# Weaving a kernel's setup into its first two passes, and moving the steps that prepare the experts' gates

## The chip, the core and the metric

The kernel runs on one core of a Trainium2 chip, in one launch. The metric is device time in microseconds, from the first to the last instruction with a little around them. The engines named below are PE (TensorE: matmuls), ACT (ScalarE), DVE (VectorE), POOL (GpSimd) and SP (SyncE, which issues the DMAs).

## The reference

An input of 32 x 256 tokens of width 128 goes through four residual blocks, each on a layer-normed input: `x += A(ln(x))`, `x += F(ln(x))`, `x += B(ln(x))`, `x += F(ln(x))`, where both F have the same weights.

- A is full attention over 256 tokens with 16 heads of 8. Its projections are "holographic": `resonance = x @ basis.T` to 32 harmonics, then `resonance @ (amp * cos(phase)).T`. The weights `amp * cos(phase)` are made in the kernel.
- B is windowed attention (8 heads of 16, windows of 32) with biases, a layer norm and a GELU feed-forward of 512.
- F is a mixture of 8 experts: `logits = x @ Wg + bg`, the two best experts, a softmax over the two, `relu(x @ W1[e] + b1[e]) @ W2[e] + b2[e]` weighted by the gate, a residual and a layer norm.

The products whose operands have to keep float32 accuracy are made of three single-pass products of rounded halves: `hi*hi + hi*lo + lo*hi`. So every such weight is split in the kernel into `w_hi` (rounded) and `w_lo` (the rest).

## The kernel before

**Tiles and passes.** 16 tiles of 512 tokens go through a pipeline of passes. A pass works on up to four tiles at once, in three lanes: the lane of A, the lane of B, and the lane of the experts (F1 and F2 by turns). Pass 0 holds only the stats and norm of A's first tile; pass 1 the rest of A for tile 0, the start of A for tile 1 and the gates of F1; by pass 3 all lanes run. Passes 0 to 4 are written out, pass 5 is a loop of 11 iterations, and the last ones are written out again.

**Order of the work.** The order of each engine's instructions inside a pass is planned on the host when the kernel is built (`lay_out`): a greedy list schedule takes, again and again, the step that can start first. Among steps that could start at the same time it takes the one with the smallest `since + PATIENCE[lane]`, where `since` is the time from which the step was ready: `PATIENCE = (0, 1, 16)` for A, B and the experts. So a step of the experts gives way to one of A that became ready up to 16 us later. Within a lane the order is fixed by hand, on every engine.

**The experts' lane.** For each expert e there are two halves c: `hidden` (PE product of e+1, ACT relu), `gate` (POOL multiplies the hidden rows by the gate row, which a DMA has spread over the partitions) and `expert_out` (PE product of e into `acc`). The gates of the next F are prepared while the other F's experts run; `RIDE` says ahead of which expert each of these steps stands: `stats`, `norm` (DVE, POOL), `turn` (PE transposes, ACT copies the high halves), `lo` (DVE: the low halves), `logits` (PE, then DVE looks for the two best), `route` (ACT exp of the gap, DVE), `gates` (PE transpose, DVE copy, SP writes the gates to DRAM and loads the rows back).

**Setup.** Before the first pass, SP issues 15 loads of weights and constants and then the first tile, `load(0)`. ACT copies all 4360 columns of split weights to `w_hi`, makes `bias2`, takes the sine of the phases (cosine by a shift) and makes the high halves of `wave`. DVE clears `bias_raw`, reduces the phases in 9 instructions, multiplies by the amplitudes, makes `w_lo`, the low halves of `bias2` and `wave`, clears six tiles, makes three casts, and then waits for all of it. PE waits on `weights_ready` for four marks before its first pass:

```python
            vec.wait_ge(weights_ready.sem, 4)      # DVE, ahead of every_pass
            pe.wait_ge(weights_ready.sem, 4)       # PE, ahead of every_pass
            every_pass(pe, "PE", {"turn": turn, "proj": proj, ...})
```

The raw weights lie in `scratch`, where A's attention later puts its probabilities (`score`, ACT). `every_pass` walks through the planned steps of an engine and calls the function of each step's name.

Of the kernel before, what the change touches and what calls it, by code (L numbers as in the profile page):

```python
# [17 lines left out]
P = 128  # L18
# [34 lines left out]
SPLIT_COLS = _at  # L53

# [83 lines left out]
PATIENCE = (0, 1, 16)  # L138
# [118 lines left out]
RIDE = {F2: {5: (("stats", 0,), ("norm", 0,),), 6: (("turn", 0,), ("lo", 0,),), 7: (("logits",), ("route",), ("gates",),)}, F1: {3: (("stats", 0,),), 5: (("norm", 0,), ("turn", 0,), ("lo", 0,), ("logits",),), 6: (("route",), ("gates",),)}}  # L257
# [242 lines left out]
def hybrid_kernel(nc, x, split_raw, wave_phase, wave_amp, direct_w, bias_rows, consts, out):  # L500
# [3 lines left out]
    with ExitStack() as ctx:  # L504
# [124 lines left out]

        raw_loaded = signal("raw_loaded")  # L630
        wave_loaded = signal("wave_loaded")
        rest_loaded = signal("rest_loaded")
        REST = 16 * 12
# [4 lines left out]
        wave_hi = signal("wave_hi")  # L638
        split_hi = signal("split_hi")
        bias_hi = signal("bias_hi")  # L640
# [37 lines left out]
        def every_pass(eng, engine, do):  # L678
# [12 lines left out]
            for n in range(LOOP + 1, len(PASSES)):  # L691
                one_pass(n, tiles + n - LOOP - 2)
# [22 lines left out]
        def _(sp):  # L715
            sp.sem_inc(x_out_free.sem, 16)
            past = CONST["mask"] + 2 * SPAN
            sp.dma_start(const[:, 0:P], consts[:, 0:P]).then_inc(rest_loaded.sem, 16)
            sp.dma_start(const[:, P:], consts[:, past:]).then_inc(rest_loaded.sem, 16)
# [5 lines left out]
            sp.dma_start(phase, wave_phase).then_inc(wave_loaded.sem, 16)  # L725
            sp.dma_start(amp, wave_amp).then_inc(wave_loaded.sem, 16)
            sp.dma_start(raw, split_raw).then_inc(raw_loaded.sem, 16)
            sp.dma_start(direct[:, :], direct_w).then_inc(rest_loaded.sem, 16)
# [3 lines left out]
            def load(first_token):  # L732
                src = x[bass.ds(first_token, TILE), :].rearrange("(j p) d -> p j d", p=P)
                sp.dma_start(x_in[:, :, :], src).then_inc(x_loaded.sem, 16)
# [41 lines left out]
            load(0)  # L776
# [5 lines left out]
        def _(pool):  # L782
            nc.gpsimd.memset(neg_half[:, :], -0.5).then_inc(neg_half_ready.sem, 1)
            pool.wait_ge(rest_loaded.sem, REST)
# [39 lines left out]
            every_pass(pool, "Pool", {"stats": stats, "norm": norm, "gate": gate})  # L824
# [3 lines left out]
        def _(act):  # L828

            act.wait_ge(raw_loaded.sem, 16)  # L830
            nc.scalar.activation(w_hi[:, :], raw, ACT.Copy).then_inc(split_hi.sem, 1)
            act.wait_ge(rest_loaded.sem, REST)
            nc.scalar.activation(bias2[:, :], bias_raw, ACT.Identity,
                                 scale=c_col("s_b")).then_inc(bias_hi.sem, 1)

            act.wait_ge(wave_angle.sem, 1)
            nc.scalar.activation(turns, phase, ACT.Sin).then_inc(wave_cos.sem, 1)
            act.wait_ge(wave_full.sem, 1)
            nc.scalar.activation(wave[:, :], amp, ACT.Identity, scale=c_col("s_w")).then_inc(wave_hi.sem, 1)
# [56 lines left out]
            def hidden(t, s, e, c):  # L896
                n = FC * e + c
                last = t.earlier(s, n, HID_SLOTS, EXPERTS * FC)
                if last:
# [7 lines left out]
                             "gelu": gelu, "route": route, "hidden": hidden})  # L907
# [3 lines left out]
        def _(vec):  # L911
# [10 lines left out]
            v.memset(bias_raw, 0.0).then_inc(bias_zeroed.sem, 1)  # L922
            vec.wait_ge(wave_loaded.sem, 32)
            setup(v.tensor_scalar(turns, phase, 0.5 / np.pi, 0.25, ALU.mult, ALU.add))
            setup(v.tensor_scalar(turns, turns, ROUND, None, ALU.add))
            setup(v.tensor_scalar(turns, turns, -ROUND, None, ALU.add))
            for part in TWO_PI:
                setup(v.scalar_tensor_tensor(phase, turns, -part, phase, ALU.mult, ALU.add))
            setup(v.tensor_scalar(phase, phase, float(np.float32(np.pi / 2)), PI_BELOW, ALU.add, ALU.min))
            v.tensor_scalar(phase, phase, -PI_BELOW, None, ALU.max).then_inc(wave_angle.sem, 1)  # L930

            vec.wait_ge(wave_cos.sem, 1)
            v.tensor_tensor(amp, amp, turns, ALU.mult).then_inc(wave_full.sem, 1)
            vec.wait_ge(split_hi.sem, 1)
            v.tensor_tensor(w_lo[:, :], raw, w_hi[:, :].bitcast(F32), ALU.subtract).then_inc(weights_ready.sem, 1)
            vec.wait_ge(bias_hi.sem, 1)
            v.scalar_tensor_tensor(bias2[:, :], bias_raw, c_col("a_b"),
                                   bias2[:, :].bitcast(F32), ALU.mult, ALU.add).then_inc(weights_ready.sem, 1)
            vec.wait_ge(wave_hi.sem, 1)
            v.scalar_tensor_tensor(wave[:, :], amp, c_col("a_w"), wave[:, :].bitcast(F32),  # L940
# [530 lines left out]
```

## Time and profile before

| what | us |
|---|---|
| median of 3 runs (2373.41 to 2375.15) | 2373.62 |
| the profiled execution, its own time | 2373.22 |
| its span, first to last instruction | 2371.4 |
| PE busy | 2090.9 (88%) |
| DVE busy | 1443.0 (61%) |
| ACT busy | 1100.6 (46%) |
| POOL busy | 874.5 (37%) |
| first instruction of the first pass (A's stats on DVE) | 41.27 |
| first matmul | 45.45 |

A row of the timeline gives the start, the duration, the engine, the line, what is written and read with shape and type, and the count of merged instructions; in square brackets stands how long the engine was idle just before, and who ended that.

### The profile page before, as it was taken

How to read it: one execution, taken by the hardware profiler on the slowest of the kernel's cores; microseconds unless marked ns; L12 is line 12 of the kernel's file. 1: busy time of each engine (PE TensorE's matmuls, PEld its weight loads, DVE VectorE, ACT ScalarE, POOL GpSimd, SP SyncE). 2: the span in 40 equal slices, each digit the busy share in tenths (PEclk: the TensorE clock that was granted, in tenths of full speed). 3: DMA queues.
4: the chain of work that ended last, by engine and by line, in shares of the span. 5: the costliest groups of instructions: out<-in, count | busy, mean ns of one | idle time of the engine just before them, and what ended most of it. 6: DMA issues, size and time to landing. Idle time of an engine off the chain costs nothing.

```text
span 2371.4 us, 47178 instructions
## 1 busy us (share of the span) xinstructions
PE 2090.9 (88%) x17952; PEld 1696.0 (72%) x17952; DVE 1443.0 (61%) x3558; ACT 1100.6 (46%) x1447; POOL 874.5 (37%) x709
## 2 busy tenths in 40 slices
PE   1677999999899898999989899898989999999876
PEld 1455777777777777777777677777767777777765
DVE  5446666667566565756656576675657656665441
ACT  2333645536354453635445364454535445453332
POOL 0031334344343433434343343444433343433523
PEclk9888999999999998999999999999999999999987
DMA  2010111101101110101110110111110111110101
GB/s 107 1 41 5 37 41 41 41 28 41 33 23 41 42 41 25 40 19 41 41 42 32 33 35 25 42 41 34 36 37 19 41 42 41 40 33 29 54 5 41
DMA packets 57512, 85.15 MB, mean 36 GB/s; under 512 B 5986, under 2 KB 24034, under 8 KB 57060
## 3 DMA queue, kind: packets, MB, share of 16 engines
q1 hardware_dynamic: 57316, 82.14, 11.1%
q8 instruction: 172, 2.82, 0.5%
q14 instruction: 24, 0.20, 0.0%
HBM read 77.40 MB, written 4.72 MB: 35 GB/s over the span
## 4 chain that ended last, share of the span: by engine, by line
PE 65%; DVE 20%; issue 9%; DMA 3%; ACT 2%; POOL 1%; SPq 0%; DVEq 0%; POOLq 0%; ACTq 0%
PE acc L1371 16%; PE one L1160 16%; PE bank L1251 9%; PE bank L1160 6%; PE one L1166 6%; PE one L1290 4%; PE bank L1256 3%; PE one L1329 2%; DMA x_in<-x_dram 2%; DVE B_sum L1009 2%; DVE q_st_A L1046 1%; DVE shift_A L1056 1%; PE bank L1223 1%; DVE F_stats L991 1%; PE acc L1363 1%
## 5 line engine op out<-in xcount | busy, mean ns | idle before, releaser
L821 POOL TENSOR_TENSOR scratch<-scratch,gate_rows 128x512 f32<-128x512 f32 x512 | 661.3, 1300 | 932.3 <-ACT scratch L903 721.3
L1371 PE MATMUL acc<-direct,scratch 128*128 128x128 f32 x4096 | 571.4, 284 | 5.0 <-POOL scratch L821 5.0
L1371 PEld LDWEIGHTS acc<-direct,scratch 128*128 128x128 f32 x4096 | 530.2, 195 | 58.4 <-POOL scratch L821 7.6
L903 ACT ACTIVATE scratch<-one,direct 128x512 f32<-128x512 f32 x512 | 351.4, 687 | 470.4 <-PE one L1160 467.6
L874 ACT ACTIVATE scratch<-bank 128x1024 f32<-128x1024 f32 (+1 forms) x384 | 348.5, 919 | 242.6 <-PE bank L1251 131.0
L1056 DVE TENSOR_REDUCE shift_A<-bank 128x4 f32<-128x1024 f32 x256 | 310.1, 1222 | 132.1 <-PE bank L1251 131.9
L1160 PE MATMUL one<-F_hi,w_hi 128*128 128x512 f32 x512 | 249.0, 486 | 5.7 <-DVE q_st_B L1062 5.7
L857 ACT ACTIVATE signed_hi<-bank,const 128x1024 fp32r<-128x1024 f32 (+1 forms) x176 | 185.2, 1070 | 146.1 <-PE bank L1223 81.7
L1160 PE MATMUL one<-F_lo,w_hi 128*128 128x512 f32 x512 | 207.7, 406 | 0.0
L1160 PE MATMUL one<-F_hi,w_lo 128*128 128x512 f32 x512 | 207.6, 405 | 0.0
L1256 PE MATMUL bank<-mask_bf,pick_bf 64*128 64x160 bf16 x2048 | 151.7, 241 | 0.0
L793 POOL TENSOR_TENSOR F_rstd<-F_var,neg_half 128x4 f32<-128x4 f32 x64 | 65.1, 1016 | 230.3 <-DVE F_var L1001 230.3
L1056 DVE TENSOR_REDUCE shift_B<-bank 128x4 f32<-128x640 f32 x128 | 103.0, 822 | 76.6 <-PE bank L1256 76.6
L1251 PE MATMUL bank<-k_st_A,q_st_A 32*128 32x256 f32 x1024 | 124.3, 337 | 13.1 <-DVE shift_A L1056 9.6
L1290 PE MATMUL one<-scratch,values_A 128*32 128x256 f32 x2048 | 132.7, 396 | 0.3 <-ACT scratch L874 0.3
L1160 PEld LDWEIGHTS one<-F_hi,w_hi 128*128 128x128 f32 x512 | 101.9, 199 | 32.1 <-DVE q_st_B L1062 9.9
L1251 PEld LDWEIGHTS bank<-k_st_A,q_st_A 32*128 32x128 f32 x1024 | 73.8, 189 | 69.4 <-issue 33.6
L1251 PE MATMUL bank<-k_st_B,q_st_B 64*128 64x160 f32 x512 | 81.2, 341 | 42.2 <-DVE k_st_B L1046 40.8
L1160 PEld LDWEIGHTS one<-F_lo,w_hi 128*128 128x128 f32 x512 | 99.6, 195 | 24.3
L1251 PE MATMUL bank<-q_st_A,k_st_A 32*128 32x256 f32 x1024 | 109.8, 308 | 5.8 <-DVE q_st_A L1062 4.1
L1160 PEld LDWEIGHTS one<-F_hi,w_lo 128*128 128x128 f32 x512 | 101.2, 198 | 3.4
L793 POOL TENSOR_TENSOR A_rstd<-A_var,neg_half 128x4 f32<-128x4 f32 x16 | 16.3, 1017 | 225.3 <-DVE A_var L1001 225.3
(176 smaller groups left out, 3599.3 us busy)
## 6 DMA issues: line engine op xcount, KB each, us to landing
gate_rows<-gates_far_F SPq DMA_DIRECT2D x256, 256.0 KB, 3.4
x_in<-x_dram SPq DMA_DIRECT2D x16, 256.0 KB, 3.3
out<-F_resid SPq DMA_DIRECT2D x16, 256.0 KB, 2.4
scratch<-split_raw_dram SPq DMA_DIRECT2D x1, 2180.0 KB, 10.2
gates_far_F<-gates_t SPq DMA_DIRECT2D x128, 4.0 KB
direct<-direct_dram SPq DMA_DIRECT2D x1, 1946.0 KB
scratch<-wave_phase_dram SPq DMA_DIRECT2D x1, 640.0 KB, 4.2
scratch<-wave_amp_dram SPq DMA_DIRECT2D x1, 640.0 KB, 5.1
```

Of the source, the lines that this page charges most:

```text
L793: nc.gpsimd.tensor_tensor(lane_of[s].rstd[:, :], lane_of[s].var[:, :], neg_half[:, :], ALU.pow).then_inc(sig[s, "rstd_ready"].sem, 1)
L821: nc.gpsimd.tensor_tensor(slot, slot, gate_rows[:, e % GATE_SLOTS, :], ALU.mult).then_inc(sig[s, "hid_gated"].sem, 1)
L857: nc.scalar.activation(signed(t, s, n), proj_bank(t, s, n), ACT.Identity, scale=c_col("s_" + kind), **kw).then_inc(sig[s, "proj_hi"].sem, 1)
L874: nc.scalar.activation(probs_of[s][:, at:at + 2, 0:n], bank[:, t.slots["score", s, q, g], :, 0:n], ACT.Exp, scale=float(DH[s]) ** -0.5).th ...
L903: nc.scalar.activation(hid[:, n % HID_SLOTS, :], one_bank(t, "hidden", s, e, c), ACT.Relu, bias=d_col("b1", at=n)).then_inc(sig[s, "hid_re ...
L1056: v.tensor_reduce(dst[:, at:at + 2, :, 3 * DH[s]], src, AX_X, ALU.max, negate=True).then_inc(sig[s, "max_taken"].sem, 1)
L1160: last = mm(dst, a if tokens is None else b, b if tokens is None else a, start=(i == 0), stop=close and i == 2)
L1166: last = nc.tensor.transpose(dst[:, block_tokens(j)], src(j), ident)
L1251: last = mm(room[:, i, cols], stay[rows, c, block_tokens(2 * seq + blk)], move[rows, c, window(s, seq, blk)], start=True, stop=(s == A))
L1256: last = mm(room[:, i, cols], pick_bf[rows, half, :], mask_bf[rows, half, blk, :], start=False, stop=(half == 1))
L1290: last = mm(ot[VCOL * i:VCOL * (i + 1), window(s, seq, blk)], v_of[s][:, 2 * seq + blk, first:first + VCOL], probs_of[s][:, at, blk * SPAN ...
L1371: last = mm(by_block(acc[:, :])[:, j, :], hid[:, n % HID_SLOTS, block_tokens(j)], d_col("w2", DIM, n * DIM), start=False, stop=(n == FC * ...
```

## The change

Three things are changed. No operation of the reference is left out or done in another way.

1. **Setup woven in.** `every_pass` takes a table `setup` and calls an entry of it ahead of the named step (or ahead of a pass, where the key is a number) in passes 0 and 1. Each engine's setup is cut in parts and put in there. The single marks that stood for everything are replaced by marks by part (`ident_loaded`, `phase_loaded`, `basis_loaded`, `amp_loaded`, `consts_loaded`, `raw_loaded`; `basis_ready`, `wave_ready`, `split_ready`, `cleared`). The split weights are loaded and split in two parts, the 512 columns of the basis and the other 3848. SP issues the first tile's load first. Clearing of seven tiles and the `w_lo` of the 3848 columns move from DVE to POOL.
2. **`PATIENCE`** of the experts' lane: 16 becomes 8.
3. **`RIDE`**: at F1's experts, `lo` of F2 moves from 6 to 7. At F2's experts, F1's `stats` move from 3 to 4, `lo` and `logits` from 5 to 6.

The planner's numbers and the walk through the steps:

```diff
-PATIENCE = (0, 1, 16)
+PATIENCE = (0, 1, 8)
-RIDE = {F2: {5: (("stats", 0,), ("norm", 0,),), 6: (("turn", 0,), ("lo", 0,),), 7: (("logits",), ("route",), ("gates",),)}, F1: {3: (("stats", 0,),), 5: (("norm", 0,), ("turn", 0,), ("lo", 0,), ("logits",),), 6: (("route",), ("gates",),)}}
+RIDE = {F2: {5: (("stats", 0,), ("norm", 0,),), 6: (("turn", 0,),), 7: (("lo", 0,), ("logits",), ("route",), ("gates",),)}, F1: {4: (("stats", 0,),), 5: (("norm", 0,), ("turn", 0,),), 6: (("lo", 0,), ("logits",), ("route",), ("gates",),)}}
...
                     name, s, *args = step
+                    if n < 2 and step in setup:
+                        setup[step]()
...
             for n in range(LOOP):
+                if n in setup:
+                    setup[n]()
                 one_pass(n, n - 1)
```

SP's loads, in their new order (the eight of `pick_raw` and `mask_raw` and the one of the bias rows follow):

```diff
+            load(0)
+            sp.dma_start(const[:, 0:P], consts[:, 0:P]).then_inc(ident_loaded.sem, 16)
+            sp.dma_start(phase, wave_phase).then_inc(phase_loaded.sem, 16)
+            sp.dma_start(raw[:, 0:BASIS], split_raw[:, 0:BASIS]).then_inc(basis_loaded.sem, 16)
+            sp.dma_start(amp, wave_amp).then_inc(amp_loaded.sem, 16)
+            sp.dma_start(const[:, P:], consts[:, past:]).then_inc(consts_loaded.sem, 16)
+            sp.dma_start(raw[:, BASIS:], split_raw[:, BASIS:]).then_inc(raw_loaded.sem, 16)
+            sp.dma_start(direct[:, :], direct_w).then_inc(rest_loaded.sem, 16)
```

POOL:

```diff
-            pool.wait_ge(rest_loaded.sem, REST)
+            nc.gpsimd.memset(bias_raw, 0.0).then_inc(bias_zeroed.sem, 1)
...
+            def clear():
+                for dst, value in ((v_of[A][:], 1.0), (shift_of[A][:], 0.0), (shift_of[B][:], 0.0), (v_of[B][:], 1.0),
+                                   (gates_of[F1][:], 0.0), (ones2[:, :].bitcast(F32), 1.0)):
+                    nc.gpsimd.memset(dst, value).then_inc(cleared.sem, 1)
+                pool.wait_ge(split_hi.sem, 1)
+                nc.gpsimd.tensor_tensor(w_lo[:, BASIS:], raw[:, BASIS:], w_hi[:, BASIS:].bitcast(F32),
+                                        ALU.subtract).then_inc(split_ready.sem, 1)
+                pool.wait_ge(rest_loaded.sem, REST)
+            every_pass(pool, "Pool", {"stats": stats, "norm": norm, "gate": gate}, {1: clear})
```

ACT:

```diff
+            def split_basis():
+                act.wait_ge(basis_loaded.sem, 16)
+                nc.scalar.activation(w_hi[:, 0:BASIS], raw[:, 0:BASIS], ACT.Copy).then_inc(basis_hi.sem, 1)
+            def consts_seen():
+                act.wait_ge(consts_loaded.sem, 16)
+            def make_wave():
+                act.wait_ge(wave_angle.sem, 1)
+                nc.scalar.activation(turns, phase, ACT.Sin).then_inc(wave_cos.sem, 1)
+                act.wait_ge(wave_full.sem, 1)
+                nc.scalar.activation(wave[:, :], amp, ACT.Identity, scale=c_col("s_w")).then_inc(wave_hi.sem, 1)
+                act.wait_ge(raw_loaded.sem, 16)
+                nc.scalar.activation(w_hi[:, BASIS:], raw[:, BASIS:], ACT.Copy).then_inc(split_hi.sem, 1)
...
+            def raw_free():
+                act.wait_ge(split_ready.sem, 1)
...
+                       {("turn", A, 0): split_basis, ("proj", A, 0): consts_seen, ("proj", A, 2): make_wave,
+                        ("project_v", A): values_cleared, ("score", A, 0, 0): raw_free, ("o_copy", A, 2): split_bias})
```

DVE:

```diff
+            def wave_turns():
+                vec.wait_ge(phase_loaded.sem, 16)
+                setup(v.tensor_scalar(turns, phase, 0.5 / np.pi, 0.25, ALU.mult, ALU.add))
+                setup(v.tensor_scalar(turns, turns, ROUND, None, ALU.add))
+                setup(v.tensor_scalar(turns, turns, -ROUND, None, ALU.add))
...
+            def wave_angles():
+                for part in TWO_PI:
+                    setup(v.scalar_tensor_tensor(phase, turns, -part, phase, ALU.mult, ALU.add))
+                vec.wait_ge(basis_hi.sem, 1)
+                v.tensor_tensor(w_lo[:, 0:BASIS], raw[:, 0:BASIS], w_hi[:, 0:BASIS].bitcast(F32),
+                                ALU.subtract).then_inc(basis_ready.sem, 1)
+            def wave_bounds():
+                setup(v.tensor_scalar(phase, phase, float(np.float32(np.pi / 2)), PI_BELOW, ALU.add, ALU.min))
+                v.tensor_scalar(phase, phase, -PI_BELOW, None, ALU.max).then_inc(wave_angle.sem, 1)
+                vec.wait_ge(consts_loaded.sem, 16)
+            def make_wave():
+                vec.wait_ge(wave_cos.sem, 1)
+                vec.wait_ge(amp_loaded.sem, 16)
+                v.tensor_tensor(amp, amp, turns, ALU.mult).then_inc(wave_full.sem, 1)
+                vec.wait_ge(wave_hi.sem, 1)
+                v.scalar_tensor_tensor(wave[:, :], amp, c_col("a_w"), wave[:, :].bitcast(F32),
+                                       ALU.mult, ALU.add).then_inc(wave_ready.sem, 1)
+                vec.wait_ge(cleared.sem, 6)
...
+                       {("norm", A, 0): wave_turns_once, ("lo", A, 0): wave_angles, ("stack", A, 0): wave_bounds,
+                        ("stack", A, 2): make_wave, ("o_turn", A, 3): make_bias, 2: all_ready})
```

PE:

```diff
-            pe.wait_ge(weights_ready.sem, 4)
...
+                       {("turn", A, 0): ident_there, ("proj", A, 0): basis_there, ("proj", A, 2): wave_there,
+                        ("turn", F1, 0): all_there, 2: all_there})
```

On DVE, `make_bias` makes the low halves of `bias2` and the three casts, and `wave_turns_once` calls `wave_turns` in pass 0 alone. On ACT, `split_bias` makes the high halves of `bias2`. `all_there` waits for `weights_ready` (4 marks), `split_ready` and `cleared`.

## Rows read from the trace of the kernel before

**Rows 1.** Windows of two passes: us; busy PE, PEld, DVE, ACT, POOL; clock; DMA
```profile
468.56:603.00 134.44, 127.95 (x1123) 103.96 (x1123) 87.27 (x222) 67.92 (x91) 54.52 (x44) 0.97 0.12 37
742.80:882.33 139.53, 127.33 (x1123) 103.62 (x1123) 89.70 (x221) 67.92 (x91) 54.65 (x44) 0.98 0.11 35
```

**Rows 2.** Timeline of the setup: DVE, ACT and SP
```profile
0.83 0.40 SPq L718 DMA_DIRECT2D const<-consts_dram  x1
12.56 0.83 DVE L924 TENSOR_SCALAR gate_rows<-scratch 128x1280 f32<-128x1280 f32 x1 [10.47 <-DMA scratch<-wave_amp_dram]
15.14 4.54 DVE L928 SCALAR_TENSOR_TENSOR scratch<-gate_rows,scratch 128x1280 f32<-128x1280 f32 x3
18.10 3.84 ACT L831 ACTIVATE w_hi<-scratch 128x4360 fp32r<-128x4360 f32 x1 [16.07 <-DMA scratch<-split_raw_dram]
24.36 1.28 ACT L837 ACT_TABLE_LOAD   x1
26.95 1.49 DVE L933 TENSOR_TENSOR scratch<-scratch,gate_rows 128x1280 f32<-128x1280 f32 x1 [5.55 <-ACT gate_rows L837]
28.48 1.36 ACT L839 ACTIVATE wave<-scratch,const 128x1280 fp32r<-128x1280 f32 x1 [1.56 <-DVE scratch L933]
34.30 1.54 DVE L940 SCALAR_TENSOR_TENSOR wave<-scratch,const,wave 128x1280 fp32r<-128x1280 f32 x1
36.79 0.91 DVE L946 MEMSET shift_B<- 128x1024 f32 x1 [0.28 <-DVE shift_A L946]
```

**Rows 3.** Timeline of the first tile's start in A, DVE, PE and ACT
```profile
41.27 0.87 DVE L991 BATCH_NORM_STATS2 A_stats<-x_in 128x6 f32<-128x128 f32 x4
44.20 1.11 DVE L1009 TENSOR_SCALAR A_y<-x_in,A_mean,A_rstd 128x128 f32<-128x128 f32 x4 [1.23 <-POOL A_rstd L793]
47.21 0.69 DVE L1034 TENSOR_TENSOR A_lo<-one,A_hi 128x512 fp32r<-128x512 f32 x1 [1.90 <-ACT A_hi L844]
47.95 0.79 PE L1160 MATMUL bank<-A_hi,w_hi 128*128 128x512 f32 x1 [1.41 <-DVE A_lo L1034]
52.20 0.69 ACT L857 ACTIVATE signed_hi<-bank,const 128x512 fp32r<-128x512 f32 x1 [0.17 <-PE bank L1160]
53.49 2.04 PE L1218 MATMUL bank<-reson,wave 128*128 128x512 f32 x4 [1.33 <-DVE reson L1046]
54.72 2.21 ACT L857 ACTIVATE signed_hi<-bank,const 128x1024 fp32r<-128x1024 f32 x2 [1.84 <-PE bank L1218]
70.48 1.02 ACT L874 ACTIVATE scratch<-bank 128x1024 f32<-128x1024 f32 x1 [7.82 <-PE bank L1251]
```

**Rows 4.** DMA issues (page): KB each, median us from issue to landing
```profile
x_in<-x_dram SPq DMA_DIRECT2D x16, 256.0 KB, 3.3
scratch<-wave_phase_dram SPq DMA_DIRECT2D x1, 640.0 KB, 4.2
```

**Rows 5.** POOL's multiply of 512 columns among the costliest groups of the page
```profile
L821 POOL TENSOR_TENSOR scratch<-scratch,gate_rows 128x512 f32<-128x512 f32 x512 | 661.3, 1300 | 932.3 <-ACT scratch L903 721.3
```

**Rows 6.** Timeline of DVE: a norm during which POOL runs three multiplies
```profile
756.40 3.74 DVE L1009 TENSOR_SCALAR F_y<-x,F_mean,F_rstd 128x128 f32<-128x128 f32 x4
```

**Rows 7.** Timeline of pass 1: ACT ahead of `o_copy` 2, DVE ahead of `o_turn` 3
```profile
106.68 0.60 ACT L882 ACTIVATE ot_sb<-one 128x512 f32<-128x512 f32 x1 [4.58 <-PE one L1290]
113.69 0.26 DVE L1074 RECIPROCAL rden_A<-one 128x16 f32<-128x16 f32 x1 [4.76 <-PE one L1166]
```

**Rows 8.** What PE waited for, whole span: us in total, times, longest
```profile
PE bank L1251 <- DVE k_st_B L1046: 40.8, 14, 3.4
PE one L1352 <- DVE gates L1132: 38.7, 31, 3.0
```

**Rows 9.** Timeline of one loop iteration: F1's gates, B's last step, F2's gates
```profile
782.12 0.33 PE L1352 MATMUL one<-const,gates 128*128 128x128 f32 x1 [1.73 <-DVE gates L1132]
785.59 0.69 DVE L1034 TENSOR_TENSOR B_lo<-one,B_hi 128x512 fp32r<-128x512 f32 x1 [1.95 <-ACT B_hi L844]
851.00 0.33 PE L1352 MATMUL one<-const,gates 128*128 128x128 f32 x1 [0.37 <-DVE gates L1132]
```

More of the change, by code:

```diff
@@ L638, in hybrid_kernel @@
         wave_hi = signal("wave_hi")
+        basis_hi = signal("basis_hi")
+        basis_ready = signal("basis_ready")
+        wave_ready = signal("wave_ready")
         split_hi = signal("split_hi")
+        cleared = signal("cleared")
+        split_ready = signal("split_ready")
         bias_hi = signal("bias_hi")
@@ L676, in hybrid_kernel, with every_pass @@
         before = {F1: A, B: F1, F2: B}
-        def every_pass(eng, engine, do):
+        def every_pass(eng, engine, do, setup={}):
             def one_pass(n, t):
@@ L841, in turn, with split_bias @@
+            def raw_free():
+                act.wait_ge(split_ready.sem, 1)
+            def split_bias():
+                act.wait_ge(rest_loaded.sem, REST)
+                nc.scalar.activation(bias2[:, :], bias_raw, ACT.Identity,
+                                     scale=c_col("s_b")).then_inc(bias_hi.sem, 1)
             def turn(t, s, n):
@@ L919, in setup @@
                 vec.wait_ge(setup_step.sem, steps[0])
[L922 to L940, printed above, removed]
-                                   ALU.mult, ALU.add).then_inc(weights_ready.sem, 1)
-            vec.wait_ge(weights_ready.sem, 3)
-            for dst, value in ((shift_of[A], 0.0), (shift_of[B], 0.0), (v_of[A], 1.0), (v_of[B], 1.0),
-                               (gates_of[F1], 0.0)):
-                setup(v.memset(dst[:], value))
@@ new lines, in wave_turns_once @@
+            def wave_turns_once():
+                if steps[0] == 0:
+                    wave_turns()
+            def wave_angles():
[8 more added lines that the diff above has]
+                vec.wait_ge(consts_loaded.sem, 16)
@@ L955, in _, with all_ready @@
+            def all_ready():
+                vec.wait_ge(weights_ready.sem, 4)
+                vec.wait_ge(wave_ready.sem, 1)
             taken = {A: 0, B: 0, F1: 0, F2: 0}
@@ L1147, in _ @@
                              "max": row_max, "shift": shift, "o_turn": o_turn, "attn_out": attn_out,
-                             "gelu_out": gelu_out, "logits": route_logits, "route": route, "gates": gates_copy, "total": total})
+                             "gelu_out": gelu_out, "logits": route_logits, "route": route, "gates": gates_copy, "total": total},
+                       {("norm", A, 0): wave_turns_once, ("lo", A, 0): wave_angles, ("stack", A, 0): wave_bounds,
+                        ("stack", A, 2): make_wave, ("o_turn", A, 3): make_bias, 2: all_ready})
         @block.tensor
@@ L1374, in expert_out, with ident_there, basis_there, wave_there @@
                 last.then_inc(sig[s, "out_mm"].sem, 1)
-            pe.wait_ge(weights_ready.sem, 4)
+            def ident_there():
+                pe.wait_ge(ident_loaded.sem, 16)
+            def basis_there():
+                pe.wait_ge(basis_ready.sem, 1)
+            def wave_there():
+                pe.wait_ge(wave_ready.sem, 1)
+            def all_there():
+                pe.wait_ge(weights_ready.sem, 4)
+                pe.wait_ge(split_ready.sem, 1)
+                pe.wait_ge(cleared.sem, 6)
             every_pass(pe, "PE", {"turn": turn, "proj": proj, "project_v": project_v, "max": max_scores, "shift": shift,
```

55 lines of the change are left out of this document (24 added, 31 removed).

## The prediction

> **What bounds the kernel now.** I read the table of busy time by stage first. In a pass with all lanes PE is busy 127.95 of 134.44 us, while DVE, the next, is at 87 (the first line, a written-out pass) [rows 1]. So the passes are PE's, and all that a better order can win there is PE's idle time, 6.5 us a pass. The loop's iteration is 139.53 us with the same busy time: some 5 us more per turn of the loop, in front of its first PE instruction. The change doesn't touch that.
>
> Second, the timeline of the start. It is the one stretch where PE doesn't set the time: its first projection starts at 47.95 [rows 3], and up to 41.27 there is only setup. DVE waits for the amplitudes' load until 12.56, and ACT for the raw weights until 18.10, because their loads stand behind ten small ones in SP's queue [rows 2]. Then DVE and ACT work in turns until `wave` is done at 34.30 + 1.54, DVE clears and casts, and only then reads the first tile.
>
> Third, PE's waits in the passes. The two largest that come back in each pass are the one for B's stacked keys (40.8 us in 14), and the one of the gates' transpose for DVE (38.7 us in 31, the longest 3.0) [rows 8]. The latter differ: for F1's gates 1.73 us, for F2's 0.37 [rows 9]; in 13 passes F1's wait is 1.73 to 1.79.
>
> **The change part by part: setup.** I lay the new start out from the old durations. SP's first slot is at 0.83 [rows 2]; the first tile's load now stands there and lands 3.3 us later [rows 4]: stats at 4.1. From stats to the reciprocal deviation on POOL it takes 44.20 - 1.23 - 41.27 = 1.7 us [rows 3]: 5.9. The phases' load is third in the queue, issued near 1.7, landing after 4.2 us [rows 4]: 5.9 too. DVE now makes three operations on the phases, 15.14 - 12.56 = 2.6 us [rows 2], which cover POOL's 1.23: 8.5. Norm 1.1 [rows 3]: 9.6. Then the three reductions of angles, 4.5 us [rows 2], which cover the transposes and ACT's copy (47.21 - 45.31 = 1.9) [rows 3] and the split of the basis: 14.1. Then `w_lo` of 512 columns and `lo`, 0.7 each by the same operation of that size [rows 3]: 15.5. With some 0.1 for hand-overs PE starts its first projection at 15.6, against 47.95: 32.3 us earlier.
>
> From here something is given back, as `wave` isn't ready. The two bounds on DVE (1.7 us, at 0.83 each [rows 2]) hide in the 4.25 us until ACT's second high half, which ends at 52.20 + 0.69 [rows 3], 4.9 after the projection's start: 20.5. Behind it ACT loads the sine's table, 1.28, and takes the sine: together 26.95 - 24.36 = 2.6. DVE's product 1.5, ACT's high halves 1.4, DVE's low halves 1.5 [rows 2]: 27.5. PE's second projections, 53.49 before [rows 3], start there. ACT meanwhile copies the other 3848 columns, 3.84 x 3848/4360 = 3.4 us [rows 2], from 26.0 to 29.4; the next high halves, due 1.2 us after PE's start [rows 3] at 28.7, wait 0.7 for it. So the point at 54.72 [rows 3] comes at 29.5: 25.2 us saved, if nothing else gets in the way.
>
> What does: POOL now clears six tiles, 3448 columns, from the moment that its deviation is done (6.9), while DVE runs its norm. A norm beside three POOL multiplies took 3.74 us [rows 6] in place of 1.11 [rows 3]: 2.6 more beside 3 x 1.3 = 3.9 us of POOL [rows 5], or 0.7 per us beside it. The trace has no large clear on POOL. By DVE's (0.91 per 1024 columns [rows 2]) they take 3.1 us, to 10.0; the norm, from 8.5, is beside 1.5 of that: 1.1 more. By POOL's multiply (1300 ns per 512 columns [rows 5]) it is 8.8 us, and each of the norm's four instructions can stand behind one clear of some 575 columns, 1.46 us: 5.8 more. Below, nothing. I take 1.1: a clear reads nothing, so it is nearer to DVE's clear than to a multiply of two sources. That leaves **24.1 saved, ends 19.4 and 25.2**.
>
> The Trainium skill ("SBUF — State Buffer", section "SBUF: two separate sides") says the same more sharply: DVE and POOL share a port pair by an exclusive lock, and the one that comes second is blocked for the other's whole instruction. The trace agrees, at 2.6 us lost to three multiplies of 1.3 [rows 5, 6]. By the rule alone, with clears as slow as multiplies, the setup would save the lower end.
>
> Edits that I cost at nothing, with their cover:
> - POOL's subtraction of 3848 columns, 1300 ns x 3848/512 = 9.8 us [rows 5], runs from 29.5 to 39.3. ACT's first exp of A waits for it (`raw_free`); it would come at 70.48 - 24.1 = 46.4 [rows 3]. Cover 7 us; behind that wait stand all of ACT's exps and PE's values. If POOL were at half speed the wait would cost 2.7.
> - `split_bias` (about 1.3 us) on ACT falls in its wait of 4.58 ahead of `o_copy` 2; `make_bias`, some 2.4 us, in DVE's 4.76 ahead of `o_turn` 3 [rows 7]. Without cover both would cost that.
> - SP's queue: the same bytes in another order. Its last load waits for POOL's clear of the bias rows, done at most 2.9 us after the start [rows 5], before that load's turn. The first tile no longer stands behind the weights. PE's `all_there` and DVE's `all_ready` come after all of this.
>
> **The planner's number and the rides.** No instruction is added or removed. Experts' steps that have been ready for over 8 us now go ahead of A's and B's, so the experts' lane runs some us earlier against the others; the rides move back by one expert, which keeps them near the same time. For F1 `logits`, `route` and `gates` now stand at one expert, as they do for F2. Before, an expert's steps lay between `logits` and `route`, and ACT's small exp stood behind the relu of that expert. So the nearest row for F1's wait is F2's 0.37; the gain would be 1.36 x 13 = 17.7. Against that, F1's gates fall into the time when A's tile is done and only B's end is left to fill PE; with nothing at all beside it the wait is 3.0 [rows 8], 1.25 x 13 = 16 worse. I take half of the gain, 8.9, as what is pulled into the wait is missing a little later.
> For the rest of the new order the trace shows no value. The wait for B's keys (40.8 us in 14) follows DVE's wait for the next tile's load and stays wherever B stands then. From the rest of the 6.5 us at most 2 a pass could go, besides the gates. I take zero.
>
> The sum, against the profiled execution's 2373.2 (its span is 2371.4; the median of the runs is 0.4 above it): 2373.2 - 24.1 - 8.9 = **2340.2**.
>
> **The rivals.**
> - *The setup alone.* The gates' wait moves with the rides, and nothing is won in the passes: 2373.2 - 24.1 = 2349, and with POOL's clears in the way and the gates 3.0, up to 2373.2 - 19.4 + 16 = 2370. For it: PE is short of other work just there, as it still waits 1.73 for F1's gates and 0.37 for F2's [rows 9].
> - *The order wins more.* Experts ahead mean that F1 ends sooner, B starts sooner, and less of B lies alone behind A. With the full 1.36 and 1 us more in 13 passes: 2373.2 - 24.1 - 30.7 = 2318.
> - *Slower: B's end bare.* Today the experts' last products fill PE from F1's gates at 782.45 until B's last step ends at 786.28 [rows 9]. If the experts are through by then, B's chain stands alone ahead of the loop's turn: up to 3.8 us a pass, x 13 = 50, so 2373.2 - 24.1 + 50 = 2399. From 1.85 us a pass on the kernel is slower than before. Against it: the planner still takes whichever step can start first, so B's steps go ahead of the experts' when they're ready less than 7 us later.
> - *The setup doesn't come off.* If the sine path or a load is later by what it gained, a saving of 8 remains: 2365.
>
> **How the numbers follow.** Forecast, setup and some of the gates' wait (2330 to 2346): 0.42. Setup alone (2346 to 2362): 0.27. More from the order (2314 to 2330): 0.18. Bare end, slower: 0.08. Setup mostly lost: 0.05. The range from 2316 to 2362 leaves out the last two and the tails of the third. A measurement of this kernel can tell about 0.2%, 4.7 us, from no change. Faster by more takes in the first three and half of the last: 0.89; within 0.2%: 0.03; slower: 0.08.
>
> **What would show it.** Right: the first projection near 16.7 and the second group near 28.6; a gap in PE of some 6 us between them, ended by DVE's `wave`; the first exp near 46 and not released by POOL; A's first residual sum 24 us earlier. F1's gates' wait under 1 us, and PE idle of a written-out pass near 5.8 in place of 6.5. Wrong: ACT's first exp released by POOL's subtraction; a norm of over 3 us in the first tile; PE idle in the passes above 6.5, above all just ahead of the loop's turn.

## The result and the profile after the change

The changed kernel takes **2298.87 us** (median of 4 runs, 2292.42 to 2299.73) against 2374.39 for the kernel before beside it: ratio 0.9675, 95% interval 0.9656 to 0.9694. The forecast was 2340.2 with a range from 2316 to 2362. The direction was right, the gain was twice the forecast's, and the time lies 17 us below the range.

PE does the same work in 73.9 us less of span (2371.4 to 2297.5). PE's busy time goes from 2090.9 to 2087.4, so 70.4 of the 73.9 us were idle time of PE.

Windows of the kernel after, cut at A's residual sums: the start, passes 2 and 3, the pass that answers to the first of [rows 1], and the ten passes with a turn of the loop. Columns as in [rows 1].

```profile
0.00:98.15 98.15, 49.57 (x324) 30.28 (x324) 52.64 (x67) 38.50 (x38) 13.78 (x14) 0.72 0.18 65
98.15:199.39 101.24, 80.50 (x591) 60.23 (x591) 56.07 (x129) 43.61 (x54) 28.17 (x23) 0.85 0.07 24
199.39:315.33 115.94, 107.50 (x964) 85.13 (x965) 77.66 (x201) 58.37 (x78) 41.58 (x34) 0.94 0.12 38
446.58:575.04 128.46, 124.81 (x1123) 101.88 (x1123) 86.28 (x221) 67.84 (x91) 54.49 (x44) 1.00 0.11 38
575.04:1934.03 1358.99, 1285.20 (x11221) 1053.23 (x11221) 865.05 (x2210) 677.60 (x901) 547.42 (x440) 0.96 0.11 36
```

The same windows of the kernel before; the fourth is the first of [rows 1].

```profile
0.00:120.15 120.15, 50.35 (x324) 30.89 (x324) 58.64 (x73) 38.73 (x37) 1.32 (x6) 0.91 0.14 53
120.15:220.52 100.37, 79.61 (x591) 60.47 (x591) 56.06 (x129) 43.53 (x54) 28.18 (x23) 0.86 0.09 25
220.52:334.91 114.39, 106.27 (x975) 84.77 (x976) 78.24 (x201) 60.16 (x80) 42.91 (x35) 0.97 0.12 38
603.00:2005.86 1402.86, 1289.90 (x11221) 1052.41 (x11221) 890.81 (x2211) 679.28 (x901) 547.33 (x440) 0.97 0.12 35
```

The start gives 120.15 - 98.15 = 22.0 us. The ten turns give 43.9, of which 39.2 are PE's idle time (1402.86 - 1289.90 = 113.0 before, 1358.99 - 1285.20 = 73.8 after), so 3.9 us of idle a pass. Passes 2 and 3 give back 2.4, and mostly not by idle time: in pass 3 PE is busy for 1.2 us more on 11 matmuls fewer, at a granted clock of 0.94 in place of 0.97. What is left, 10.4, comes from the other passes; the first window of [rows 1], for one, falls from 134.44 to 128.46, with idle 6.5 to 3.65 and the clock 0.97 to 1.00.

What PE waited for in the kernel after, whole span: us in total, times, longest.

```profile
PE bank L1308 <- DVE k_st_B L1101: 25.8, 13, 2.5
PE one L1223 <- issue: 25.0, 10, 2.8
PE one L1217 <- issue: 16.2, 10, 2.3
PE one L1409 <- DVE gates L1187: 14.6, 18, 3.0
```

And three rows of the same view of the kernel before that stood in no group.

```profile
PE one L1160 <- DVE q_st_B L1062: 5.7, 13, 0.4
PE bank L1251 <- DVE q_st_B L1062: 5.4, 7, 0.9
PE one L1166 <- issue: 38.4, 10, 4.3
```

Against [rows 8] the wait for the gates falls by 24.1 (F1's is gone, 18 waits are left of 31), the one for B's keys by 15.0, and the two for B's queries, 11.1, are gone. These make 50.2 us. The waits called "issue", at the turn of the loop, stay: 38.4 and a second row of 5.2 before, 25.0 and 16.2 after.

Timelines of the start of the kernel after: DVE, POOL, PE and ACT.

```profile
6.65 0.65 POOL L843 MEMSET values_A<- 128x668 f32 x1
...
9.29 0.52 POOL L843 MEMSET ones<- 128x512 f32 x1
...
7.14 3.35 DVE L966 TENSOR_SCALAR gate_rows<-scratch 128x1280 f32<-128x1280 f32 x1 [1.61 <-DMA scratch<-wave_phase_dram]
10.53 0.83 DVE L967 TENSOR_SCALAR gate_rows<-gate_rows 128x1280 f32<-128x1280 f32 x1
12.25 1.11 DVE L1064 TENSOR_SCALAR A_y<-x_in,A_mean,A_rstd 128x128 f32<-128x128 f32 x4
19.29 0.76 PE L1217 MATMUL bank<-A_hi,w_hi 128*128 128x512 f32 x1 [4.69 <-DVE A_lo L1089]
31.33 2.08 PE L1275 MATMUL bank<-reson,wave 128*128 128x512 f32 x4 [7.87 <-DVE wave L991]
32.90 2.19 ACT L897 ACTIVATE signed_hi<-bank,const 128x1024 fp32r<-128x1024 f32 x2
33.07 8.36 POOL L845 TENSOR_TENSOR w_lo<-scratch,w_hi 128x3848 fp32r<-128x3848 f32 x1 [23.26 <-ACT w_hi L868]
48.76 1.28 ACT L914 ACT_TABLE_LOAD   x1 [9.18 <-PE bank L1308]
```

The point at 54.72 in [rows 3] comes at 32.90. The first exp comes behind a table load that PE released, 7.3 us after POOL's subtraction ended at 41.43: that cover held. POOL's clears came too, but hit another operation than the forecast said: DVE's first one on the phases took 3.35 us where the next, the same on the same number of columns, took 0.83. It ended at 10.49, behind the last of six clears in a row; the norm, at 12.25, wasn't touched.

### The profile page after: what moved, and what is told of

Read it like the earlier page. It is cut to its first block, busy times and chain, and to the rows that moved or that the text cites. A ratio compares the mean times of both kernels' runs of the same rounds, so it can differ in the third digit from the quotient of the medians.

```text
span 2297.5 us, 47147 instructions
## 1 busy us (share of the span) xinstructions
PE 2087.4 (91%) x17952; PEld 1697.9 (74%) x17952; DVE 1407.4 (61%) x3551; ACT 1098.3 (48%) x1448; POOL 886.7 (39%) x717
## 3 DMA queue, kind: packets, MB, share of 16 engines
q1 hardware_dynamic: 57460, 82.14, 11.1%
## 4 chain that ended last, share of the span: by engine, by line
PE 70%; DVE 16%; issue 8%; DMA 2%; ACT 2%; POOL 1%; SPq 0%; DVEq 0%; POOLq 0%; ACTq 0%
PE one L1217 17%; PE acc L1428 17%; PE bank L1308 10%; PE one L1223 6%; PE bank L1217 6%; PE one L1347 5%; PE bank L1313 3%; PE one L1386 2%; DMA x_in<-x_dram 2%; DVE B_sum L1064 2%; DVE q_st_A L1101 2%; DVE shift_A L1111 1%; PE bank L1280 1%; PE acc L1420 1%; DVE F_stats L1046 1%
## 5 line engine op out<-in xcount | busy, mean ns | idle before, releaser
L1308 PE MATMUL bank<-k_st_B,q_st_B 64*128 64x160 f32 x512 | 78.3, 332 | 27.0 <-DVE k_st_B L1101 25.8
L1308 PEld LDWEIGHTS bank<-q_st_A,k_st_A 32*128 32x128 f32 x1024 | 75.2, 190 | 34.2 <-DVE q_st_A L1117 11.1
```

The source lines that it names most:

```text
L1308: last = mm(room[:, i, cols], stay[rows, c, block_tokens(2 * seq + blk)], move[rows, c, window(s, seq, blk)], start=True, stop=(s == A))
```

## Experiments

After this result the theory was: the setup and the order are two separate gains, and the order's comes from PE's idle time in every pass, for F1's gates, for B's keys and for B's queries. The rivals: one half of the order does it alone; or the start's gain is what shifts the passes; and for what idle time remains, that the wait for B's keys is the next tile's load, against its being the order's too.

A short form is used below: *the number* is the planner's patience with the experts' lane (16 before, 8 after), *the rides* are the places of the gates' steps, *the order* is both.

### The setup alone

```diff
-PATIENCE = (0, 1, 8)
+PATIENCE = (0, 1, 16)
# and RIDE as before; all else of the changed kernel
```

> The woven setup with the old planner number (16) and the old rides. Theory (the parts add up): the first residual sum of A comes 22.0 us earlier, as in the changed kernel, and every pass behind it is as before, so 2374.4 - 22 = 2352 us, and F1's gates wait 1.73 us again in each pass. Rival (the passes gain because they start from another point in the plan or in time, whatever the order): over a third of the 52 us that the passes gained shows here too, so below 2335.

Measured: 2358.52 us against 2375.15, ratio 0.9933 (0.9911 to 0.9955), so 16.6 us. Windows of passes 2 and 3:

```profile
98.20:199.66 101.46, 80.92 (x591) 61.13 (x591) 56.07 (x130) 43.63 (x54) 28.18 (x23) 0.84 0.08 24
199.66:317.02 117.36, 109.63 (x975) 87.47 (x976) 78.26 (x201) 60.17 (x80) 42.99 (x35) 0.94 0.12 37
```

The first residual sum is as early as in the changed kernel, 98.20. But these two passes take 4.1 us longer than before, with PE busy for 4.7 more on the same instructions: the granted clock is 0.84 and 0.94 where it was 0.86 and 0.97. Pass 4 adds 2.4. So in this profile 22 us came off the start and 6.5 of them were given back by PE's clock in the passes behind it. That isn't a fixed price of a shorter start. With the new order, passes 2 to 4 take 346.27 us behind the old setup (the order alone, below), 348.43 in the changed kernel and 347.05 with POOL's clears early, whose start is the shortest of the three.

### The order alone, and each half of it

```diff
 # the kernel before, three times:
-PATIENCE = (0, 1, 16)
+PATIENCE = (0, 1, 8)        # the number alone; the order alone
-RIDE = ... F1: {3: stats, 5: norm turn lo logits, 6: route gates}
+RIDE = ... F1: {4: stats, 5: norm turn, 6: lo logits route gates}   # the rides alone; the order alone
```

> Number and rides new, setup as before. Theory (the parts add up): 2374.4 - 75.5 + 22 = 2321 us, with the loop's iteration at 135.9 us as in the changed kernel. Rival (the gain of the passes needs the new start): over 2340.

> The kernel before with the planner's 8 in place of 16, old rides, old setup. Theory (the planner's number and the rides belong together): with the experts earlier and the rides not moved, F1's stats ride at an expert that now comes before A's residual sum, so the lane waits for A and part of the gain is lost: -10 to -35 us, 2340 to 2364. Rival A (the number alone does it): 2374.4 - 52 = 2322. Rival B (the rides alone do it): 2374, within 5.

> The kernel before with the new rides alone. Theory (they belong together): F1's logits now stand right before its gates, late in a lane that runs as late as before, with only B's end beside them, so the gates' wait grows from 1.73 towards the 3.0 that it is where nothing stands beside it: 2374 to 2390. Rival A (the number alone does it): 2374, within 5. Rival B (the rides alone do it): the gates' wait falls to 0.4 and the time to about 2322.

Measured: the order alone 2317.54, ratio 0.9759 (0.9738 to 0.9780), 57.6 us faster. The number alone 2475.49, ratio 1.0412 (1.0378 to 1.0445), 100 us **slower**. The rides alone 2376.18, ratio 0.9999 (0.9985 to 1.0014), no change. With the setup alone the order alone makes 16.6 + 57.6 = 74.2 of the 75.5 measured: the setup and the order add up, but the order's two halves don't. Neither is worth anything without the other. None of the expectations had the number alone slower than before, and with the rides alone the gates' wait fell where the theory had it grow.

The rides alone do take the gates' wait down, from 38.7 to 27.9, but PE then stands for ACT's copy of B's sum (0.7 before). In the ten turns PE is idle for 9.8 us less than before and busy for 13.5 more, at a granted clock of 0.95 in place of 0.97. Waits of PE in that run:

```profile
PE one L1352 <- DVE gates L1132: 27.9, 31, 3.0
PE one L1166 <- ACT B_sum L882: 10.9, 14, 0.8
```

With the number alone PE waited 44.8 us in 21 for POOL's multiplies. Its ten turns take 84.3 us more than before, 31.9 of it idle time of PE and 52.3 busy time, at a granted clock of 0.93. Timelines of POOL and PE behind A's residual sum at 1060.97:

```profile
1066.49 1.02 POOL L793 TENSOR_TENSOR A_rstd<-A_var,neg_half 128x4 f32<-128x4 f32 x1 [6.35 <-DVE A_var L1001]
1068.10 1.07 POOL L793 TENSOR_TENSOR F_rstd<-F_var,neg_half 128x4 f32<-128x4 f32 x1 [0.59 <-DVE F_var L1001]
1069.14 1.26 POOL L821 TENSOR_TENSOR scratch<-scratch,gate_rows 128x512 f32<-128x512 f32 x1
1070.46 2.08 PE L1371 MATMUL acc<-direct,scratch 128*128 128x128 f32 x8 [3.52 <-POOL scratch L821]
```

POOL's queue is in order. F1's deviation rides ahead of a gate multiply, waits for A's residual and the statistics, and the multiply that PE needs stands behind it.

### One ride at a time

```diff
 # the kernel before with the number at 8, and
-RIDE = ... F1: {3: (("stats", 0,),), ...
+RIDE = ... F1: {4: (("stats", 0,),), ...      # the first run: this ride alone
# the second run: all of F1's new rides, F2's old; the third: F2's new ride alone
```

> The kernel before, with the planner's number at 8 and one single ride moved: F1's first statistics from its expert 3 to expert 4; the other rides and the setup are those of before. With the number alone (2475 us) POOL's reciprocal deviation of F1 stood ahead of three gate multiplies and waited for A's residual, and PE waited for POOL (44.8 us in 21 waits). Theory: this one ride is what the number needs. The waits of PE for POOL go, and the time falls to 2317 to 2330 us, next to the kernel with the whole new order and the old setup (2317.5); F1's gates stay where they were, so at most the gates' part (some 0.9 us a pass, 11 us) is missing. Rival: the rides of lo, logits, route and gates matter as much. Then the time stays above 2350 us, with the waits for POOL gone but the experts' lane held up elsewhere.

> The kernel before (its old setup) with the planner's number at 8 and the new rides of F1 alone (statistics at expert 4, lo and logits beside route and gates at expert 6); F2's lo stays at expert 6. Moving F1's statistics alone changed nothing (2478 us). Theory: F1's lo and logits are what the number lacks. With them one expert early, PE, ACT and DVE do F1's chain ahead of A's own start, and A's first operations and B's keys wait. Then this kernel is within 10 us of the one with all new rides (2317.5). Rival: F2's lo is what is lacking; then it stays above 2420 us.

> The kernel before (its old setup) with the planner's number at 8 and the new ride of F2 alone (lo at expert 7 in place of 6); F1's rides stay as before. By the theory that F1's lo and logits are what the number lacks it stays near 2475 us, the time of the number alone. By the rival it falls to within 10 us of 2317.5. If both kernels lie between, the two lanes share it.

Measured: F1's statistics alone 2478.2, ratio 1.0445 (1.0417 to 1.0474): the theory fell. F1's rides 2312.35, ratio 0.9733 (0.9702 to 0.9764), which is all of the order's gain. F2's ride alone 2478.52, ratio 1.0431 (1.0392 to 1.0470), nothing. The first and the second of these kernels differ in F1's `lo` and `logits` alone, so these are what the number lacks. Whether both have to move, and whether they do it without the ride of the statistics, wasn't run.

The first of these runs shows why a wait that goes is not yet a gain. PE's waits for POOL did fall, from 44.8 to 8.3, but the time stayed. What PE waited for in it:

```profile
PE one L1166 <- DVE shift_A L1056: 45.6, 32, 2.0
```

Timelines of DVE and PE in the same run, some 45 us ahead of the residual sum at 1211.35:

```profile
1166.44 0.19 DVE L1101 TENSOR_TENSOR logits<-one,direct 128x32 f32<-128x32 f32 x1 [0.43 <-PE one L1160]
...
1167.80 1.21 DVE L1056 TENSOR_REDUCE shift_A<-bank 128x4 f32<-128x1024 f32 x1
1169.06 1.12 PE L1166 MATMUL one<-const,shift_A 128*128 128x128 f32 x4 [1.99 <-DVE shift_A L1056]
```

The window behind that wait:

```profile
1169.00:1173.00 4.00, 3.94 (x32) 2.08 (x36) 1.77 (x11) 0.00 (x0) 0.00 (x0) 0.50 0.02 4
```

F2's logits and its search for the two best experts, 1.4 us of small operations on DVE, stand in front of the maximum that A's next scores need; PE waits 2 us for it, and the next 4 us it runs at half clock. In this run the logits' products of F2 begin 46.4 us ahead of A's next residual sum (1164.90 and 1211.35), in the kernels before and after 36.4: F2's steps have slid into A's maxima. They have in the other two slow kernels of these runs too (some 45 us, with the number alone and with F2's ride), and not in the two that gain, F1's rides and the order alone (36.2 and 36.4). The ten turns of this run take 75.1 us more than those of the kernel before, 36.6 of it idle time of PE and 38.5 busy time, at a granted clock of 0.95 in place of 0.97. So about half of the loss is PE's clock and not a wait. That the slide causes all of it is argued from where the steps stand; no run holds F2's steps in place with the rest as it is.

### The clears at the start of POOL's program

```diff
 nc.gpsimd.memset(bias_raw, 0.0).then_inc(bias_zeroed.sem, 1)
+for dst, value in (six clears): nc.gpsimd.memset(dst, value).then_inc(cleared.sem, 1)
 ...
 def clear():
-    for dst, value in (six clears): ...
```

> The changed kernel, with POOL's six clears of the setup moved from behind its first reciprocal deviation to the start of its program, ahead of DVE's first instruction on the phases. In the changed kernel DVE's first operation on the phases took 3.35 us beside six clears of 3.44 us in a row, where it took 0.83 alone. Theory: DVE's operation was held by the clears; it comes back to 0.83, the first projection starts some 2.5 us earlier (16.8 in place of 19.3), and A's first residual sum comes at some 95.6 in place of 98.15. Rival: the operation was slow as it waited for its data or its engine, and stays near 3.3; nothing moves. In either case the passes don't change, and the whole time falls by 0 to 3 us (2296 to 2299), which a comparison can hardly tell; the reading is the start's timeline.

Measured: 2298.9, ratio 0.9685 (0.9663 to 0.9707), which the changed kernel's 0.9675 can't be told from. Timelines of the start, DVE and PE:

```profile
6.56 0.83 DVE L966 TENSOR_SCALAR gate_rows<-scratch 128x1280 f32<-128x1280 f32 x1 [0.98 <-DMA scratch<-wave_phase_dram]
16.18 0.76 PE L1217 MATMUL bank<-A_hi,w_hi 128*128 128x512 f32 x1 [4.69 <-DVE A_lo L1089]
28.02 2.07 PE L1275 MATMUL bank<-reson,wave 128*128 128x512 f32 x4 [8.05 <-DVE wave L991]
```

The operation is back at 0.83, so POOL's clears were what held it; the first residual sum comes at 95.49, 2.7 us earlier. The median of the whole time doesn't show it.

### The next tile's input loaded ahead

In the kernel before and after, DVE stands for the next tile's load behind A's residual sum, and B's queries and keys stand behind DVE. Timelines of DVE and PE of the kernel after, one turn of the loop:

```profile
1122.15 0.69 DVE L1140 TENSOR_TENSOR x<-one,x_in 128x512 f32<-128x512 f32 x1 [1.48 <-PE one L1367]
1126.17 0.87 DVE L1046 BATCH_NORM_STATS2 A_stats<-x_in 128x6 f32<-128x128 f32 x4 [3.33 <-DMA x_in<-x_dram]
1129.01 1.27 DVE L1101 SCALAR_TENSOR_TENSOR k_st_B<-bank,const,signed_hi 128x1024 fp32r<-128x1024 f32 x1
1127.25 1.05 PE L1428 MATMUL acc<-direct,scratch 128*128 128x128 f32 x8
1130.42 0.34 PE L1308 MATMUL bank<-k_st_B,q_st_B 64*128 64x160 f32 x2 [2.11 <-DVE k_st_B L1101]
```

The edit, on the kernel after, on the kernel before, and on the kernel after with the clears moved as well:

```diff
+x_next = probs_of[A][:, GROUPS - 1, :].rearrange("p (j d) -> p j d", j=J)   # free behind A's last values
 # SP, from A's residual sum to A's last o_copy:
-sp.wait_ge(sig[A, "x_ready"].sem, sig[A, "x_ready"].at(t, 1))
+sp.wait_ge(sig[A, "pv_done"].sem, sig[A, "pv_done"].at(t, NSEQ * QUADS[A]))
 # ACT, at the norm of A:
+nc.scalar.activation(x_in[:, :, :], x_next, ACT.Copy).then_inc(x_copied.sem, 1)
```

DVE's statistics and norm of A read `x_next` itself; only the residual sum waits for ACT's copy.

> The changed kernel, with the next tile's input loaded ahead: SP issues the load behind A's last values, into a part of A's scores that is free by then, and ACT copies it to its place in A's next pass. One copy of 512 columns by ACT a pass is added; no work is left out. In the changed kernel DVE stands some 3 us ahead of A's statistics, until the load that is issued behind A's residual has landed, and PE waits 2.3 to 3.0 us a pass for B's stacked keys behind that. Theory: PE's wait for B's keys (25.8 us in 13) is that load, and goes; an iteration of the loop becomes 2 to 5 us shorter (136 to some 132), and the whole time 2240 to 2275 us. Rival: behind that wait stands another one at the same place (DVE's work ahead of B's keys, which only begins earlier), or the experts have no steps to fill in; then it stays within 10 us of 2299.

> The kernel before with the next tile's input loaded ahead, as in the run of that edit on the changed kernel, which took 42 us off it. In the kernel before, PE waits 2.8 to 3.4 us a pass for B's stacked keys (40.8 us in 14), and in a pass without a turn of the loop runs 7 us at half clock behind it. Theory: that wait is the load's alone; it goes and the time falls by 45 to 65 us, to 2310 to 2330. Rival: without the wait PE runs into the next thing that is late, B's queries (0.86 us a pass) and the gates (1.73), which grow; then 15 to 40 us, to 2335 to 2360.

> The changed kernel with both edits: the clears at the start of POOL's program, and the next tile's input loaded ahead. Theory: the two lie in different stretches and add up: 0 to 3 us below the kernel that only loads ahead. Rival: the earlier first residual makes the second and third pass longer by as much, as the first 22 us of the new setup lost 5 there; then the two are the same within 1 us.

Measured: on the kernel after 2256.63, ratio to the kernel before 0.9500 (0.9479 to 0.9520), 42.2 us below the changed kernel. On the kernel before 2322.36, ratio 0.9774 (0.9755 to 0.9793), 55.1 us. With the clears 2254.31, ratio 0.9494 (0.9473 to 0.9515). The last is **44.6 us below the changed kernel**, and the lowest median here; from the first it can't be told apart.

Of the run on the kernel after, DVE's and PE's timelines at the same place, and the window of its ten turns:

```profile
1098.84 0.69 DVE L1158 TENSOR_TENSOR x<-one,x_in 128x512 f32<-128x512 f32 x1 [1.55 <-PE one L1385]
1099.45 0.67 DVE L1063 BATCH_NORM_STATS2 A_stats<-scratch 128x6 f32<-128x128 f32 x3
1102.28 1.28 DVE L1118 SCALAR_TENSOR_TENSOR k_st_B<-bank,const,signed_hi 128x1024 fp32r<-128x1024 f32 x1
1104.86 0.34 PE L1326 MATMUL bank<-k_st_B,q_st_B 64*128 64x160 f32 x2
```

```profile
567.23:1897.66 1330.43, 1272.18 (x11221) 1042.67 (x11220) 868.00 (x2210) 683.35 (x911) 548.12 (x440) 0.97 0.12 37
```

DVE goes on at once, and PE has no wait there any more. The ten turns are 28.6 us shorter (1358.99 to 1330.43). Only 15.5 of it is idle time (73.8 to 58.3, as the waits at the loop's turn grow from 41.2 to 46.8); 13.0 is busy time on the same instructions, so PE's clock (13.1 between the two kernels with the clears early). Windows of a turn from 8 us behind A's residual sum on, first of the kernel after, then of the one with the load ahead:

```profile
857.75:861.75 4.00, 3.78 (x35) 3.44 (x36) 3.90 (x17) 0.69 (x1) 0.51 (x2) 0.75 0.02 4
```

```profile
840.77:844.77 4.00, 4.00 (x45) 3.41 (x44) 2.86 (x4) 1.38 (x2) 2.99 (x3) 1.00 0.00 0
```

Behind the wait the granted clock is 0.75, with 35 matmuls in 4 us; without the wait it is 1.00, with 45. Not every such wait is followed by a lower clock. Over the 8 us that start there, the kernel after has 0.57 to 0.79 in the first four of its ten turns and 1.00 in the other six, though the waits are 1.91 to 2.50 us in all ten. With the load ahead it is 1.00 in all ten.

On the kernel before, where the wait was longer, the time came out in the theory's range. The wait for B's keys goes (40.8 to 0.2), and the gates' stays (38.6). But a part of the rival came too, as B's queries do grow into the gap. Their two waits go from 11.1 us to 17.0, of which this one was 5.4 in 7 waits before:

```profile
PE bank L1269 <- DVE q_st_B L1079: 11.3, 13, 0.9
```

The order and the load ahead overlap by 55.1 - 42.2 = 13 us, about the 15.0 by which the order had already cut the wait for B's keys.

### The planner told of the load

```diff
-BY_DMA = {("gate", "gates"): 5.5, ("stats", "attn_out"): 0.0}
+BY_DMA = {("gate", "gates"): 5.5, ("stats", "attn_out"): 3.0}
```

> The changed kernel with one number of the planner's changed: A's next statistics are counted as ready 3 us behind A's residual sum, the time that the load of the next tile takes, in place of 0. Nothing is loaded earlier. Theory: the wait for B's keys is DVE standing in its queue behind a step that the planner put too early; told of it, the planner puts other steps ahead, the wait (25.8 us in 13) goes for the most part, and the time falls by 15 to 40 us, to 2260 to 2285. Rival: the whole order shifts as it did with the number alone, and other waits appear; then it is no faster, or slower by up to 180 us.

Measured: 2688.96, ratio 1.1304 (1.1279 to 1.1329): 390 us slower than the changed kernel, over twice the rival's worst. What PE waited for:

```profile
PE bank L1308 <- ACT scratch L914: 49.0, 62, 1.2
PE bank L1308 <- DVE shift_A L1111: 45.1, 62, 1.3
```

PE now waits 62 times each for ACT's exps and DVE's maxima of A, neither of which stands among the waits of the kernel after with more than 10, and F2's logits begin 23.5 us ahead of the residual sum. PE's wait for B's keys did go, from 25.8 us to 0.2; a number that is truer to the load made a worse order.

## Why the prediction was wrong

**The start: right in the main, 2.1 us off.** Forecast 24.1, measured 22.0 at the first residual sum. The first projection was due at 16.7 and came at 19.29. The phases' load landed in time for 7.14, not 5.9. The clears held the phases' first operation by 3.35 - 0.83 = 2.5 us, not the norm by 1.1. My own layout has DVE on the phases from 5.9 to 8.5 and the clears from 6.9 on, yet I charged the clears to the norm alone. With the clears out of the way the projections come at 16.18 and 28.02, against 15.6 and 27.5 laid out without them. The Trainium skill ("SBUF — State Buffer", section "SBUF: two separate sides") speaks of an exclusive lock, where the second comer is blocked for the whole instruction of the first. The trace agrees and goes further: DVE's operation came during the first clear and was held for the other five as well, as it ended at 10.49, 0.68 us behind the last clear's end at 9.81. My price of 0.7 us per us of POOL beside it was too low: 2.5 us were lost to 2.67 us of clears.

**POOL's subtraction, the bias, SP's queue at nothing: right.** The subtraction took 8.36 (9.8 estimated), and the first exp was released by PE. ACT's and DVE's work on the bias, 1.25 us from 80.10 and 2.1 from 86.64, was done before the next thing that PE sent them.

**What the start saves is not what the kernel saves.** I carried 24.1 to the end. Alone it was worth 16.6; in that profile 6.5 went to PE's clock in passes 2 to 4. This step of the sum was not in any of my cases.

**"I take half of the gain, 8.9": wrong.** The gates' wait fell by 24.1, more than my upper price of 17.7, as F1's wait doesn't go to F2's 0.37 but to nothing: in a turn of the kernel after, PE runs products of B's queries and keys and of B's values from 1018.11 to 1022.12, between the last of F1's logits and the transpose of its gates, and isn't idle. I argued that the gates would fall where only B's end is left; they fall into B's attention.

**"For the rest ... I take zero": the step that cost most.** I had a bound, 2 us a pass, and took nothing of it. The waits for B's keys and queries fell by 15.0 and 11.1, which is 26.1 in 13 passes, or 2.0 a pass: all of the bound. I argued that the wait for B's keys stays, as it follows DVE's wait for the load. DVE's wait did stay (3.33 us in the turn shown), but PE's doesn't have to: it has more of the experts' steps to do meanwhile. In the middle of the loop that is one more group of products, the 1.05 us at 1127.25, and 2.1 us of wait in place of 3.3. A wait on another engine sets when the data come, not how long PE is idle. With the bound taken in full and F1's wait of 1.73 gone, the sum is 2373.2 - 24.1 - 13 x 3.73 = 2300.6. That this lands so near is partly luck: it has 24.1 for the setup and 48.5 for the order, where the runs of each alone gave 16.6 and 57.6.

**The rivals.** "The order wins more" was the nearest, at 0.18, but its price of 1 us a pass took half of the bound. Its mechanism, that F1 ends sooner and less of B lies alone, is shown by no run by itself; what the waits show is that PE's gaps are filled. "B's end bare" didn't come in the changed kernel, yet a slower kernel was near: with the number and without F1's rides it is 100 us slower, with PE waiting for POOL's queue and for A's maxima and its clock lower, none of which I had named. I had treated the rides as what "keeps them near the same time"; they are what makes the number possible.

**What stays open.** Why passes 2 to 4 run at a lower clock in some kernels with the new setup wasn't tried by itself: pass 3 took 115.94 in the kernel after, 113.51 with the clears early and 111.05 in the fastest version, at clocks of 0.94 to 0.98. And the runs show that F1's `lo` and `logits` decide whether F2's steps slide into A's, not by which step of the planner they do.

## What to carry to other kernels

Take a bound on idle time seriously when the work is reordered on the engine that sets the time: an idle gap there shrinks by the other ready work that is put in, even if the wait that caused it stays on its engine. Price an order as one thing: its halves were worth +100 and 0, and together -58, and look at the in-order queues (POOL, DVE) for a step that waits ahead of one that is needed. And look for the wait itself: loading the next input ahead took away what the order could only fill, and with it the lower clock of PE that followed in some turns.

## What the runs showed of the hardware

- One DVE operation of 1280 columns, which came during the first of six POOL clears in a row, was held until the last had ended, 3.35 us in place of 0.83, though each clear took 0.20 to 0.95.
- POOL cleared 1024 columns in 0.95 us, near to DVE's 0.91 [rows 2], and subtracted 3848 columns in 8.36, 2.2 ns a column against 2.5 for its multiply of 512 [rows 5].
- Waits of some 2 us of PE cost nearly as much again: behind them PE ran in some turns for a few us at the lower of its two clocks (1.2 in place of 2.4 GHz; 0.50 granted in the slow kernel shown, a mean of 0.57 to 0.79 over 8 us in four of ten turns of the kernel after), and taking the waits away gave 13.0 us of busy time in ten turns beside 15.5 of idle.
